# Who fetches the expert tiles, and five smaller moves in a two-layer graph and mixture-of-experts kernel

## The chip, the cores and the metric

The kernel runs on 1 core of one Trainium2 chip. The metric is the device time of one execution in microseconds (us), all inputs and outputs in device memory. The engines of the core are named PE (TensorE, matmuls), DVE (VectorE), ACT (ScalarE), POOL (GpSimd) and SP (SyncE, which here only issues DMAs).

## The reference

Everything is float32; N = 2048 rows, D = 256 columns. Four blocks add to `x`:

```python
x = x + gcn2(layernorm(x), adj)          # relu(A' (x W1) + b1), then A' (h W12) + b12, A' = d^-1/2 adj d^-1/2
x = x + layernorm_affine(moe0(layernorm(x)) + layernorm(x))   # 16 experts, 2 per row
x = x + relu(A'' layernorm(x) W)         # A'' = normalised adj + I
x = x + moe1(layernorm(x))               # 8 experts, 2 per row
# moe0: gate_e = softmax over experts, kept for the top 2
#   out = sum_e gate_e * (relu(x W1[e] + b1[e]) W2[e] + b2[e])         W1[e]: 256x1024, W2[e]: 1024x256
# moe1: gate_e = top-2 softmax, made to sum to 1; gelu for relu
```

A gate is never negative, so `gate * relu(h) = relu(gate * h)`.

## The kernel before

**Numbers.** A float32 matrix is split in a high part (`float32r`, written by ACT with a Copy) and the rest (`lo`, written by DVE or POOL as a difference); a product is then three matmuls, hi x hi, lo x hi and hi x lo.

**Stages, in order of time.** `gnn12` (0 to about 160 us) does the first graph block; `rows(0)` (to 283) ends it, norms every row, computes the gates and sends each row to the DRAM array `xs_d` twice, once for each of its two experts, in a region for each expert (`send`, POOL, an indirect DMA); `experts(0)` (to 632) runs the 16 experts; `combine` (to about 710) reads the sum back, norms it, adds it, norms again, turns and projects it with `Wg3` for the third block; `rows(1)` (to 820) and `experts(1)` (to the end) are as before with 8 experts.

**Experts.** The work is cut in tiles of 128 rows of one expert: 40 tiles in layer 0 and 36 in layer 1 in this run. The number of tiles and their experts are known only at run time, from `table`, which each engine reads for itself (`look`, `value_load`). The first 32 tiles run in a loop with 4 tiles in its body (after a few that stand before it), the others in loops that test whether the tile is used. Rows that fill up an expert's last tile are dummies: `expert_loads` on SP writes 128 dummy rows behind the last real row of each expert (16 or 8 DMAs, the "pads", each after a `value_load` of its place).

Each engine has its own program, in order, and they wait for each other by semaphores. In tile t PE does, in this order: `x_t(t+2)` turns the rows of tile t+2, `down(t-1)` the second product of the tile before (24 matmuls), `h_t(t)` turns the hidden rows, `up(t+1)` the first product of the next (12 wide matmuls). ACT: the activation of `hrow` (2 halves), `x_hi(t+1)` (xThi, and a copy of the gates and row numbers to `side`), `fetch(t+3)` (reads the tile's place from `table`, waits until `side` of tile t+1 is copied, issues the DMA that brings `xg`), `hThi` (2 halves), `weigh(t-1)` (multiplies the result by its gate). DVE: bias to `hrow` (2 halves), `x_lo(t+1)`, `add_b2(t-1)`, `hTlo` (2 halves). POOL: `scatter(t-1)`, an indirect DMA that adds `y_sb` to the sum in DRAM; it waits until the scatter before has landed.

**Opening tiles.** The first tile of an expert opens it: in that tile the weights of the *next* expert are split, in between: ACT writes `w1hi` (2 instructions) after its fetch and `w2hi` (2) at its end, DVE writes `w1lo` (2) before `add_b2` and `hTlo`, POOL writes `w2lo` (2) in its code of the tile after. There is one raw buffer for W1 and one for W2: SP loads the W2 of the expert after next when both halves of `w2lo` are written (`w2_split`), and ACT waits for that load before its next `w2hi`. In layer 0 the tiles that open are 0, 3, 6, 8, 10, 12, 13, 16, 18, 21, 24, 26, 30, 33 and 35; in layer 1 (tiles counted from 0 again) 0, 3, 7, 12, 18, 23 and 28.

**Start of a stage of experts.** ACT waits for all sends, then fetches tile 0; then it waits for all pads (`pad_rest`), fetches tile 1 and only then writes `xThi` of tile 0. **Combine.** For each of 5 groups of row tiles: DVE takes the mean and variance of the sum (`stat(yacc)`), POOL raises to the power -1/2, DVE makes the shift, ACT norms, DVE scales and adds to `R`, takes the second mean and variance (`stat(R)`), POOL, DVE and ACT again (`normal3`, xn3), PE turns and projects, ACT and DVE write `Xhi` and `Xlo`. The lines that matter most:

```python
ins = act.activation(xn3[:, T % UB, :], R[:, T, :], ACT.Identity, bias=nshift[:, T:T + 1], scale=rstd[:, T:T + 1])
act.wait_ge(S(f"side{l}"), t - 1)      # in fetch, then the DMA of xg
pool.wait_ge(S(f"y_out{l}"), 16 * t)   # in scatter: all scatters before have landed
```

## Time and profile before

| what | value |
|---|---|
| median of 3 runs (lowest, highest) | 1113.5 us (1113.06, 1117.82) |
| the profiled execution: its time, its span | 1115.57 us, 1113.9 us |
| mean granted TensorE clock | 0.928 of full |
| PE busy | 939.4 us, 84% of the span |
| DVE, ACT, POOL busy | 619.0, 522.0, 387.4 us |
| DMA | 147.67 MB, mean 133 GB/s |

The profile is one execution taken by the hardware profiler; times in the trace count from its first instruction. "Idle before, releaser" is the time that an engine stood still before an instruction and whose semaphore ended it. A suffix q (ACTq, SPq) means the engine's sequencer, which issues DMAs and reads registers. Matmul times are modelled at their ends. The granted clock (PEclk) is 1.00 at 2.4 GHz and 0.50 at 1.2 GHz.

### The profile page before, as it was taken

What the parts mean: (1) busy time and instruction counts of PE and PEld (TensorE: products, weight loads), DVE (VectorE), ACT (ScalarE), POOL (GpSimd) and SP (SyncE); (2) the same over time, 40 slices, a digit from 0 to 9 for tenths busy, and PEclk for the clock granted to TensorE, in tenths of its full rate; (3) what the DMA queues carried; (4) which work ended last, traced back from release to release, by engine and by line L of the source; (5) the groups of instructions that cost most, each with busy time, mean ns of one, the idle gap of its engine ahead of it and who ended that gap; (6) DMA issues with size and microseconds to landing.
All of it is one profiled execution on the core that took longest, in us unless ns stands there. A gap on an engine that the chain in (4) does not pass through costs nothing.

```text
span 1113.9 us, 22822 instructions
## 1 busy us (share of the span) xinstructions
PE 939.4 (84%) x6022; PEld 833.0 (75%) x6023; DVE 619.0 (56%) x1348; ACT 522.0 (47%) x952; POOL 387.4 (35%) x360
## 2 busy tenths in 40 slices
PE   7899999996389879998998646899748999999995
PEld 6557789985278768887877535899728898898884
DVE  7744566787165544545545456578736555545442
ACT  5243444442165645556545235454416545545541
POOL 3010002365035444444344321336623343234321
PEclk9999999998599988998998968999959999999998
DMA  9800012223655665646456291512365445344221
GB/s 369 335 0 1 20 57 87 70 74 112 217 149 178 211 191 179 184 134 187 104 165 208 29 371 82 193 51 79 103 209 167 109 129 139 78 95 134 40 36 25
DMA packets 82893, 147.67 MB, mean 133 GB/s; under 512 B 7696, under 2 KB 66448, under 8 KB 78736
## 3 DMA queue, kind: packets, MB, share of 16 engines
q1 hardware_dynamic: 57008, 115.42, 29.4%
q0 software_dynamic: 14016, 19.41, 9.2%
q10 hardware_dynamic: 11808, 12.10, 3.7%
q8 instruction: 30, 0.49, 0.2%
q14 instruction: 31, 0.25, 0.1%
...
## 4 chain that ended last, share of the span: by engine, by line
PE 54%; DVE 15%; issue 8%; ACT 8%; DMA 5%; POOL 3%; ACTq 3%; SPq 2%; DVEq 1%; POOLq 0%
PE PS L1728 6%; PE PS L1730 5%; PE PS L1729 5%; PE PS L1701 5%; PE PS L1703 5%; PE PS L1702 5%; PE PS L1717 4%; PE PS L1467 3%; DMA xg<-xs_d 3%; DVE hTlo L1388 2%; PE PS L1520 2%; PE PS L1525 2%; POOL powers L450 2%; PE PS L1521 2%; PE PS L1481 2%
## 5 line engine op out<-in xcount | busy, mean ns | idle before, releaser
L1728 PE MATMUL PS<-w2hi,hThi 128*128 (+1 forms) x608 | 186.9, 307 | 34.5 <-DVE hTlo L1388 33.6
L1730 PE MATMUL PS<-w2hi,hTlo 128*128 (+1 forms) x608 | 180.6, 297 | 0.0
L1729 PE MATMUL PS<-w2lo,hThi 128*128 (+1 forms) x608 | 180.4, 297 | 0.0
L1728 PEld LDWEIGHTS PS<-w2hi,hThi 128*128 128x128 f32 x608 | 125.0, 206 | 41.0 <-issue 40.7
L914 ACT ACTIVATE hrow<-hrow 128x512 f32<-128x512 f32 x152 | 93.0, 628 | 123.7 <-DVE hrow L1374 123.3
L1701 PE MATMUL PS<-w1hi,xThi 128*128 (+1 forms) x312 | 131.9, 423 | 18.9 <-DVE xTlo L1351 14.6
L1520 PE MATMUL PS<-Xhi,Uhi 128*128 128x256 f32 x512 | 130.1, 292 | 11.7 <-ACT Uhi L671 7.8
L1374 DVE TENSOR_TENSOR hrow<-PS,b_bc 128x512 f32<-128x512 f32 x152 | 101.4, 687 | 63.0 <-PE PS L1703 43.1
L1044 DVE TENSOR_TENSOR Ulo<-AT,Uhi 128x1024 fp32r<-128x1024 f32 x86 | 105.0, 1227 | 53.6 <-ACT Uhi L671 53.2
L569 POOL TENSOR_TENSOR w2lo<-raw,w2hi 128x1024 f32 (+1 forms) x44 | 113.1, 2790 | 49.3 <-issue 49.3
L929 ACT ACTIVATE hThi<-PS 128x512 fp32r<-128x512 f32 x152 | 82.1, 592 | 97.8 <-PE PS L1717 97.8
L1729 PEld LDWEIGHTS PS<-w2lo,hThi 128*128 128x128 f32 x608 | 125.2, 206 | 0.0
L1521 PE MATMUL PS<-Xlo,Uhi 128*128 128x256 f32 x512 | 125.2, 283 | 0.0
L1730 PEld LDWEIGHTS PS<-w2hi,hTlo 128*128 128x128 f32 x608 | 125.1, 206 | 0.0
L1703 PE MATMUL PS<-w1hi,xTlo 128*128 (+1 forms) x312 | 125.1, 401 | 0.0
L1702 PE MATMUL PS<-w1lo,xThi 128*128 (+1 forms) x312 | 124.1, 398 | 0.0
L1388 DVE TENSOR_TENSOR hTlo<-PS,hThi 128x512 fp32r<-128x512 f32 x152 | 97.7, 684 | 20.4 <-ACT hThi L929 20.0
L1520 PEld LDWEIGHTS PS<-Xhi,Uhi 128*128 128x128 f32 x512 | 97.6, 191 | 14.8 <-issue 9.9
L450 POOL TENSOR_TENSOR powers<-to_pow,half 128x1 f32<-128x1 f32 (+2 forms) x46 | 52.6, 1144 | 145.4 <-DVE to_pow L1077 93.5
L671 ACT ACTIVATE Uhi<-AT 128x1024 fp32r<-128x1024 f32 x86 | 88.8, 1049 | 22.0 <-PE PS L1482 14.0
L1521 PEld LDWEIGHTS PS<-Xlo,Uhi 128*128 128x128 f32 x512 | 97.8, 191 | 0.1
L561 POOL DMA_INDIRECT acc_d<-y_sb,idx_use x40 | 65.4, 1634 | 88.5 <-ACT y_sb L902 71.8
...
## 6 DMA issues: line engine op xcount, KB each, us to landing
raw<-in_L_ffn_W_dram SPq DMA_DIRECT2D x48, 1024.0 KB, 5.2
AT<-in_adj_dram SPq DMA_DIRECT2D x32, 1024.0 KB, 14.6
...
```

The lines of the kernel that those rows point to most:

```text
L569: pool.tensor_tensor(w2lo[:, slot_w, 4 * q:4 * q + 4, :].rearrange("p a c d -> p (a c) d"), raw2[:, 4 * q:4 * q + 4, :], w2hi[:, slot_w, 4 ...
L1044: dve.tensor_tensor(unit_dst(Ulo[n % 2][:], n), unit_src(n), unit_dst(Uhi[n % 2][:].bitcast(F32), n), ALU.subtract).then_inc(S("alo"), 1)
L1374: dve.tensor_tensor(hrow[:, b * BANK:(b + 1) * BANK], PS[:, H_PS[b], :], bias, ALU.add).then_inc(S(f"h_biased{l}"), 1)
L1388: dve.tensor_tensor(hTlo[:, b * HCB:(b + 1) * HCB, :], PS[:, HT_PS[b], :].rearrange("p (c t) -> p c t", c=HCB), hThi[:, b * HCB:(b + 1) * ...
L1520: pe.matmul(PS[:, o_bank(l, m), 0:D], hi, Xhi[:, j, :], start=(j == 0), stop=False)
L1521: ins = pe.matmul(PS[:, o_bank(l, m), 0:D], hi, Xlo[:, j, :], start=False, stop=False)
L1701: pe.matmul(PS[:, H_PS[b], :], xThi[:, k, :], hi, start=(k == 0), stop=False)
L1702: pe.matmul(PS[:, H_PS[b], :], xThi[:, k, :], lo, start=False, stop=False)
L1703: ins = pe.matmul(PS[:, H_PS[b], :], xTlo[:, k, :], hi, start=False, stop=(k == KD - 1))
L1728: pe.matmul(yp, hThi[:, k, :], hi, start=(k == 0), stop=False)
L1729: pe.matmul(yp, hThi[:, k, :], lo, start=False, stop=False)
L1730: ins = pe.matmul(yp, hTlo[:, k, :], hi, start=False, stop=(k == HC - 1))
```

## The change

1. **Fetch.** The fetch of tile t+3 goes from ACT to POOL, at the start of POOL's code of tile t, ahead of `w2lo` and of `scatter(t-1)`. ACT keeps the fetches of tiles 0, 1 and 2. The copy to `side` goes from ACT to DVE (after `x_lo`). PE turns x one tile later: `x_t(t+1)` in tile t.
2. **Gate in layer 0.** DVE copies the tile's gate to `gate_col` ahead of the bias; ACT's relu takes it as its scale; DVE adds `gate * b2` in `add_b2`; `weigh` on ACT is dropped there. Layer 1 keeps it.
3. **First tiles.** SP loads the weights of expert 1 ahead of the pads; ACT waits for the pads of experts 1 to 3 alone (`pad_next`) ahead of tile 1; POOL waits for the others (`pad_rest`) ahead of its fetch of tile 4.
4. **Projection in combine.** xn3 is the centred row alone, `R - mean`; the factor rstd goes into `dsr = dis * rstd`, which scales `Xhi` and `Xlo` after the projection. `-mean` is written right after `stat(R)`.
5. **Filler on PE**, whose results nothing reads: 12 turns of the identity after `total`, 30 after `tabled` (both layers), and 5 matmuls of 512 columns in combine once the first variance of the sum is there.
6. DVE waits, ahead of its large addition to `R` at the start of combine, until POOL has passed its last scatter (`scattered`). `send` loses two waits that others imply.

ACT's program in layer 0, tile 1 (the first with a branch on "opens"), before: `hrow` is the activation, `raw` the loaded W1, `xg_131` the fetched tile.

```order
L914 ACTIVATE hrow<-hrow 128x512 x2
L895 ACTIVATE xThi<-PS 128x256
L897 ACTIVATE side<-xg_131 128x32
L878 TENSOR_LOAD table
L878 ISA x2
L881 ISA
L881 DMA xg_131<-xs_d 128x288
L924 REGISTER_ALU
L924 COMPARE_AND_BRANCH
L884 ISA
L885 ISA
L885 ACTIVATE w1hi<-raw_120 128x1024
```

The same place now:

```order
L926 ACTIVATE hrow<-hrow,gate_col 128x512 x2
L908 ACTIVATE xThi<-PS 128x256
L935 REGISTER_ALU
L935 COMPARE_AND_BRANCH
L897 ISA
L898 ISA
L898 ACTIVATE w1hi<-raw_122 128x1024
```

The copy to `side`, the register load from `table` and the DMA are gone from between xThi and w1hi. POOL's program in layer 0 from the scatter of tile 0 on, before:

```order
L561 DMA acc_d<-y_sb_136,idx_use 2176x256
L269 TENSOR_LOAD table
L269 ISA x2
L583 REGISTER_ALU
L583 COMPARE_AND_BRANCH
L567 ISA
L569 ISA
L569 TENSOR_TENSOR w2lo<-raw_121,w2hi 128x1024
```

and now, where a register load and the DMA of `xg` stand between the scatter and `w2lo`:

```order
L562 DMA acc_d<-y_sb_138,idx_use 2176x256
L568 TENSOR_LOAD table
L568 ISA x2
L570 ISA
L570 DMA xg_134<-xs_d 128x288
L271 TENSOR_LOAD table
L271 ISA x2
L592 REGISTER_ALU
L592 COMPARE_AND_BRANCH
L575 ISA
L577 ISA
L577 TENSOR_TENSOR w2lo<-raw_123,w2hi 128x1024
```

The diff, cut to its core:

```diff
@@ SP, expert_loads
                 sp.dma_start(b2_bc[:, 0, :], B2[l][0:1, :].to_broadcast([P, D])).then_inc(S("b_in"), 16)
+                load(1, 1)
                 sp.wait_ge(S("pads"), l + 1)
...
-                    sp.dma_start(xs_d[l][ds(row, P), :], dummy[:]).then_inc(S(f"pad_first{l}" if e == 0 else f"pad_rest{l}"), 16)
-                for e in range(1, 4):
+                    sp.dma_start(xs_d[l][ds(row, P), :], dummy[:]).then_inc(S(f"pad_first{l}" if e == 0 else f"pad_next{l}" if e < 4 else f"pad_rest{l}"), 16)
+                for e in range(2, 4):
                     load(e, e)
@@ POOL, send
-                pool.wait_ge(S("slots"), NBT * l + b + 1)
                 pool.wait_ge(S("gates"), NBT * l + b + 1)
-                pool.wait_ge(S("xn_r"), NT * l + n + 1)
@@ POOL, expert_moves
+                def fetch(pair, odd):
+                    t = 2 * pair + odd
+                    row = pool.value_load(table[0:1, 2, ds(t, 1)], min_val=0, max_val=E * REGION)
+                    pool.wait_ge(S(f"side{l}"), t - 1)
+                    pool.dma_start(xg[odd][:], xs_d[l][ds(row * P, P), :]).then_inc(S(f"xg{odd}_in{l}"), 16)
...
                 def tile(pair, odd, second=False):
+                    fetch(*tile_at(pair, odd, 3))
...
+                pool.wait_ge(S("routed"), l + 1)
+                pool.wait_ge(S(f"pad_next{l}"), 16 * 3)
+                fetch(1, 1)
+                pool.wait_ge(S(f"pad_rest{l}"), 16 * (E - 4))
                 tile(0, 1, second=True)
...
                 scatter(pair, 1)
+                pool.sem_inc(S("scattered"), 1)
@@ ACT, combine and experts
-                        ins = act.activation(xn3[:, T % UB, :], R[:, T, :], ACT.Identity, bias=nshift[:, T:T + 1],
-                                             scale=rstd[:, T:T + 1])
+                        ins = act.activation(xn3[:, T % UB, :], R[:, T, :], ACT.Identity, bias=nshift[:, T:T + 1])
...
-                    act.activation(side[:, ds((t % XB) * SIDE, SIDE)], xg[odd][:, D:RW], ACT.Copy).then_inc(S(f"side{l}"), 1)
...
-                                       func).then_inc(S(f"h_act{l}"), 1)
+                                       func, scale=gate_col[:, odd:odd + 1] if l == 0 else 1.0).then_inc(S(f"h_act{l}"), 1)
                     x_hi(t + 1, 1 - odd)
-                    fetch(*tile_at(pair, odd, 3))
...
-                        weigh(*tile_at(pair, odd, -1), e_before)
+                        if l == 1:
+                            weigh(*tile_at(pair, odd, -1), e_before)
...
-                act.wait_ge(S(f"pad_rest{l}"), 16 * (E - 1))
+                act.wait_ge(S(f"pad_next{l}"), 16 * 3)
@@ DVE
+                    if src is R:
+                        dve.tensor_scalar(nshift[:, tiles], mv[:, tiles, 0], -1.0, None, ALU.mult).then_inc(S("x_shift3"), 1)
...
+                def scale3(g, n):
+                    tiles = slice(*GROUPS[g])
+                    dve.wait_ge(S("cmb_rstd"), n)
+                    dve.tensor_tensor(dsr[:, tiles], dis[:, 1, tiles], rstd[:, tiles], ALU.mult).then_inc(S("scale3"), 1)
...
+                dve.wait_ge(S("scattered"), 1)
                 c.done(dve.tensor_tensor(R[:], R[:], gb_bc[:, 1, :].unsqueeze(1).to_broadcast([P, NT, D]), ALU.add))
...
+                    dve.tensor_copy(side[:, ds((t % XB) * SIDE, SIDE)], xg[odd][:, D:RW]).then_inc(S(f"side{l}"), 1)
...
+                        dve.wait_ge(S("gate_col"), t + 1)
+                        dve.scalar_tensor_tensor(y_sb[odd][:], b2, gate_col[:, odd:odd + 1], PS[:, Y_PS, 0:D],
+                                                 ALU.mult, ALU.add).then_inc(S(f"y_ready{l}"), 1)
@@ PE
                 pe.matmul(PS[:, bank, TOTAL_AT:TOTAL_AT + E], ones[:], Mcum[:, NBT, 0:E], start=True, stop=True).then_inc(S("total"), 1)
+                for n in range(12):
+                    pe.transpose(PS[:, XT0_PS[0], 0:P], ident, ident)
...
+                for n in range(30):
+                    pe.transpose(PS[:, XT0_PS[0], 0:P], ident, ident)
...
+                pe.wait_ge(S("cmb_vare"), 1)
+                for n in range(5):
+                    pe.matmul(PS[:, P3_PS[1], :], ident, Wg3[:].rearrange("p k d -> p (k d)"), start=True, stop=True)
...
-                    x_t(pair + 1, odd)
+                    x_t(*tile_at(pair, odd, 1))
```

## Rows read from the trace of the kernel before

**Rows 1.** Waits of PE, 300 to 635 us: in total, times, longest

```profile
PE PS L1728 <- DVE hTlo L1388: 21.0, 13, 2.5
```

**Rows 2.** Window of one tile: length, busy (count) PE, PEld, DVE, ACT, POOL, PEclk, DMA

```profile
470.03:476.75 6.72, 6.72 (x49) 6.17 (x47) 3.43 (x6) 3.14 (x7) 1.75 (x2) 1.00 0.46 85
```

**Rows 3.** Windows of the 14 opening tiles of layer 0 after its first

```profile
365.90:374.38 8.48, 6.98 (x49) 6.20 (x48) 5.32 (x8) 6.81 (x11) 3.41 (x3) 1.00 0.66 210
...
476.75:487.05 10.30, 8.46 (x49) 7.70 (x48) 5.51 (x8) 6.81 (x11) 4.29 (x4) 0.83 0.53 173
...
sum 143.22, PE 114.55 PEld 102.33 DVE 76.75 ACT 94.85 POOL 57.17; mean PE 8.18 PEld 7.31 DVE 5.48 ACT 6.77 POOL 4.08
```

**Rows 4.** Windows of the 6 opening tiles of layer 1 after its first: sum

```profile
sum 57.18, PE 46.15 PEld 41.47 DVE 33.02 ACT 40.73 POOL 22.08; mean PE 7.69 PEld 6.91 DVE 5.50 ACT 6.79 POOL 3.68
```

**Rows 5.** Windows of the 5 other tiles in which PE waited for xg: sum

```profile
sum 38.36, PE 34.89 PEld 30.48 DVE 17.65 ACT 16.02 POOL 12.24; mean PE 6.98 PEld 6.10 DVE 3.53 ACT 3.20 POOL 2.45
```

**Rows 6.** Timeline of opening tile 21: start, us, engine, line, what [idle before <-releaser]

```profile
475.23 0.36 ACT L895 ACTIVATE xThi<-PS 128x256 fp32r<-128x256 f32 x1
...
475.90 0.34 ACTq L881 DMA_DIRECT2D xg<-xs_d  x1
477.30 2.01 ACT L885 ACTIVATE w1hi<-raw 128x1024 f32 x2 [1.58 <-issue]
478.57 2.36 DVE L1345 TENSOR_TENSOR w1lo<-raw,w1hi 128x1024 f32 x2 [2.52 <-ACT w1hi L885]
481.19 1.28 DVE L1388 TENSOR_TENSOR hTlo<-PS,hThi 128x512 fp32r<-128x512 f32 x2
481.99 1.99 ACT L890 ACTIVATE w2hi<-raw 128x1024 f32 x2
```

**Rows 7.** Timeline of the tile after it, POOL

```profile
483.98 5.29 POOL L569 TENSOR_TENSOR w2lo<-raw,w2hi 128x1024 f32 x2
```

**Rows 8.** DMA issues of the page: count, KB each, median us to landing

```profile
raw<-in_L_ffn_W_dram SPq DMA_DIRECT2D x48, 1024.0 KB, 5.2
```

**Rows 9.** Timeline, start of the experts of layer 0

```profile
277.21 17.36 SPq L366 DMA_DIRECT2D xs_d<-dummy  x16
...
285.74 0.69 PE L1709 MATMUL PS<-ident,xg 128*128 128x128 f32 x2 [5.87 <-DMA xg<-xs_d]
...
297.34 0.38 ACT L895 ACTIVATE xThi<-PS 128x256 fp32r<-128x256 f32 x1 [23.78 <-issue]
...
298.24 0.80 PE L1701 MATMUL PS<-w1hi,xThi 128*128 128x512 f32 x1 [11.80 <-DVE xTlo L1351]
```

**Rows 10.** Timeline, start of the experts of layer 1

```profile
822.40 0.69 PE L1709 MATMUL PS<-ident,xg 128*128 128x128 f32 x2 [6.08 <-DMA xg<-xs_d]
```

**Rows 11.** Window of the first `up` of layer 1

```profile
826.00:831.30 5.30, 5.30 (x13) 3.78 (x13) 0.69 (x1) 1.91 (x2) 0.00 (x0) 0.50 0.98 328
```

**Rows 12.** Timeline, from experts to combine

```profile
632.64 4.42 DVE L1244 TENSOR_TENSOR R<-R,gb_bc 128x4096 f32<-128x4096 f32 x1
...
634.31 4.19 POOL L561 DMA_INDIRECT acc_d<-y_sb,idx_use  x1 [2.54 <-ACT y_sb L902]
...
652.64 1.09 ACT L752 ACTIVATE xn<-R,nshift,powers 128x256 f32<-128x256 f32 x2 [4.40 <-DVE nshift L1225]
...
671.22 1.82 POOL L450 TENSOR_TENSOR powers<-to_pow,half 128x4 f32<-128x4 f32 x1 [13.42 <-DVE to_pow L1216]
...
673.27 2.07 ACT L752 ACTIVATE xn<-R,nshift,powers 128x256 f32<-128x256 f32 x4 [5.86 <-DVE nshift L1225]
```

**Rows 13.** Timeline of rows(1): two sends beside additions on DVE

```profile
760.20 0.99 POOL L498 DMA_INDIRECT xs_d<-xrA,slot  x1 [0.30 <-issue]
760.23 1.23 DVE L1044 TENSOR_TENSOR Ulo<-AT,Uhi 128x1024 fp32r<-128x1024 f32 x1
761.38 0.41 DVE L1073 TENSOR_TENSOR R<-R,u_sb 128x256 f32<-128x256 f32 x1
761.49 1.15 POOL L498 DMA_INDIRECT xs_d<-xrA,slot  x1 [0.30 <-issue]
```

More of the change, by code:

```diff
@@ L768, in s3_hi @@
                         act.activation(Xhi[:, T, :], PS[:, P3_PS[T // 2 % 2], (T % 2) * D:(T % 2 + 1) * D], ACT.Copy,
-                                       scale=dis[:, 1, T:T + 1]).then_inc(S("s3_hi"), 1)
+                                       scale=dsr[:, T:T + 1]).then_inc(S("s3_hi"), 1)
                 normal(0)
@@ L878, in fetch @@
                     row = act.value_load(table[0:1, 2, ds(t, 1)], min_val=0, max_val=E * REGION)
-                    if not isinstance(t, int) or t > 1:
+                    if t > 1:
                         act.wait_ge(S(f"side{l}"), t - 1)
-                    act.dma_start(xg[odd][:], xs_d[l][ds(row * P, P), :]).then_inc(S(f"xg{odd}_in{l}"), 16)
+                    act.dma_start(xg[odd][:], xs_d[l][ds(row * P, P), :]).then_inc(S(f"xg{odd}_first{l}"), 16)
                 def split1_dyn(e, k):
@@ L977, in experts @@
                 pair = act.value_load(last[0:1, l:l + 1], min_val=SURE[l] // 2 - 1, max_val=SURE[l] // 2 + RUN * RUNS[l] - 1)
-                weigh(pair, 1, E - 1)
+                if l == 1:
+                    weigh(pair, 1, E - 1)
                 for odd in range(2):
-                    act.wait_ge(S(f"xg{odd}_in{l}"), 16 * (pair + 3 - odd))
+                    act.wait_ge(S(f"xg{odd}_in{l}"), 16 * (pair + 1))
                     act.sem_inc(S("fetched"), 1)
@@ L1250, in combine @@
                 added(1)
-                shift_c(0, 3, "x_shift3")
-                shift_c(1, 4, "x_shift3")
+                scale3(0, 3)
+                scale3(1, 4)
                 loaded(2)
@@ L1358, in add_b2 @@
                         dve.wait_ge(S(f"y_out{l}"), 16 * (t - 1))
-                    dve.tensor_tensor(y_sb[odd][:], PS[:, Y_PS, 0:D], b2_bc[:, ds(slot, 1), :].rearrange("p a d -> p (a d)"),
-                                      ALU.add).then_inc(S(f"y_biased{l}"), 1)
+                    b2 = b2_bc[:, ds(e % 4, 1), :].rearrange("p a d -> p (a d)")
+                    if l == 0:
+                        dve.wait_ge(S("gate_col"), t + 1)
+                        dve.scalar_tensor_tensor(y_sb[odd][:], b2, gate_col[:, odd:odd + 1], PS[:, Y_PS, 0:D],
+                                                 ALU.mult, ALU.add).then_inc(S(f"y_ready{l}"), 1)
+                    else:
+                        dve.tensor_tensor(y_sb[odd][:], PS[:, Y_PS, 0:D], b2, ALU.add).then_inc(S(f"y_biased{l}"), 1)
                 def tile(pair, odd, first=False, second=False, seen=None, ahead=False):
@@ L1368, in tile @@
                         (e, opens), (e_before, _) = seen or (look(dve, l, t), look(dve, l, t - 1))
+                    if l == 0:
+                        dve.wait_ge(S(f"side{l}"), t + 1)
+                        if not (first or second):
+                            dve.wait_ge(S(f"y_ready{l}"), t - 1)
+                        dve.tensor_copy(gate_col[:, odd:odd + 1], side[:, ds((t % XB) * SIDE + GATE - D + e, 1)]).then_inc(S("gate_col"), 1)
                     for b in range(HB):
@@ L1706, in x_t @@
                 def x_t(pair, odd):
-                    pe.wait_ge(S(f"xg{odd}_in{l}"), 16 * (pair + 1))
+                    if isinstance(pair, int) and 2 * pair + odd < 3:
+                        pe.wait_ge(S(f"xg{odd}_first{l}"), 16 * (pair + 1))
+                    else:
+                        pe.wait_ge(S(f"xg{odd}_in{l}"), 16 * (pair - 1 + odd))
                     for k in range(KD):
```

21 lines of the change are left out of this document (11 added, 10 removed).

## The prediction

> **What bounds the kernel now.** I read the waits of PE first, because PE is busy 84% of the span, then windows of single tiles, then the timeline of one tile that goes well and one that does not. A regular tile takes 6.72 us, and PE is busy in all of it at full clock [rows 2]: nothing on other engines can shorten it. The stages of experts hold 40 + 36 = 76 tiles, so 511 us are matmuls at their floor. The loss is in tiles that open an expert: PE waits 13 times for the second hTlo in layer 0, 21.0 us in total, 2.5 at most [rows 1], and in windows the 14 opening tiles take 143.2 us, 49.1 more than 14 x 6.72 = 94.1 [rows 3]; the six of layer 1 take 57.2, which is 16.9 more [rows 4]; five other tiles, where PE waits for xg, lose 38.4 - 33.6 = 4.8 [rows 5].
>
> The reader is to see a second loss inside the first. Tile 8 takes 8.48: PE stands still 8.48 - 6.98 = 1.50 and the clock stays at 1.00. Tile 21 takes 10.30: 1.84 of stillness, and then the same work keeps PE busy 8.46 instead of 6.72, with a granted clock of 0.83 in the mean [rows 3]. So 1.84 us of waiting cost 3.58, and 1.50 cost 1.76.
>
> Why is hTlo late? In tile 21 ACT ends xThi at 475.59, sends the DMA of xg at 475.90 and starts w1hi only at 477.30, with the releaser "issue": it waited for its own sequencer, which had a copy, a register load, the DMA and a look at the table before it. DVE then starts w1lo at 478.57, and in its order hTlo comes after w1lo, at 481.19 to 482.47 [rows 6]. PE's 1.84 of stillness ended with it; had hTlo been 1.3 earlier, 0.5 would be left.
>
> **The change part by part.**
>
> *Fetch and side off ACT.* The copy of side, the register load and the DMA go from between xThi and w1hi. The span from 475.59 to 477.30 is 1.7; the look at the table and the branch stay, and can run while ACT still does xThi. I take 0.4 for what is left, so w1hi starts 1.3 earlier. The bounds are 0.3 (the DMA's own 0.34) and 1.7. In layer 0 0.35 is given back: relu reads its scale from a tile (two halves, and one more small DVE copy ahead of the bias), so the gain there is about 1.0. A gap of 1.84 becomes 0.5 in layer 1 and 0.9 in layer 0, and gaps of 2.5 (first tile of a pass of the loop) become 1.2 and 1.5. All are under the 1.50 to 1.84 between which the clock begins to fall, so the clock loss goes too. Layer 1: the six keep about 0.6 each, 3.6, which is 13.3 less than 16.9. Its experts have 3 tiles or more, so the next paragraph does not touch them. The first tile of each layer gains 1.3 as well: 2.6. The side copy on DVE lies in DVE's wait for w1hi (2.52 idle [rows 6]) and costs nothing.
>
> *Fetch on POOL: what is queued behind it.* The fetch of tile t+3 now stands ahead of w2lo in POOL's order, and it waits for side of tile t+1. Take an expert of 2 tiles, opened at t, times from the start of tile t, which now takes 7.6. ACT can write w2hi at about 2.4 to 4.4, so w2lo could be done at 9. But POOL's code of tile t+1 first waits for side of t+2, which DVE writes after the bias and x_lo of its own tile t+1, at about 7.6; then comes the DMA. No plain DMA from POOL is in the trace: the nearest rows are its indirect DMAs of the same 128 rows, 0.99 [rows 13], after about 0.8 of dispatch, and ACT's 0.34 [rows 6] below it. I take 1.0 + 0.8, the row that is nearest. So w2lo runs from 9.4 for 5.29 [rows 7] to 14.7. Only then does SP load the next W2, 5.2 to landing [rows 8] and about 0.7 for the bias behind it: 20.6. ACT wants that W2 in tile t+2, which starts at 7.6 + 6.7 = 14.3, at 16.7. It is held 4, its activation of tile t+3 comes 2.4 too late for PE, and x_lo behind it another 0.8; with a clock that may fall once, 3.2 to 5. I take 4.2 for the tile after each expert of 2 tiles: 8, 10, 18, 26 and 35, together 21. Tile 12 has an expert of one tile, where PE also waits for w1lo: 5.4 (6.7 now, less 1.3). Tile 13 is behind it and waits for both w2lo and the W2 load: 7.3. The other seven keep 0.9: 6.3. Sum 40.0, against 49.1: layer 0 gains only 9.1 of its 49. Bounds: 14 x 0.9 = 12.6 kept if the load never holds (gain 36.5), and no gain at all at 5 to 6 per tile.
>
> *xg.* The DMA is asked for about as early as before and is needed one tile (6.72) later. The longest lag of POOL that I find is its 5.29 of w2lo. So the waits for xg go: 4.8, bounds 0 and 4.8 plus what of tile 35 (13.19) is such a wait.
>
> *First tiles.* In layer 0 x of tile 0 was turned at 286.43, but ACT wrote xThi at 297.34: it stood behind the 16 DMAs from SP, 277.21 to 294.57, 1.1 each, and their landing; up started at 298.24, 0.90 after xThi began [rows 9]. Now ACT waits for the pads of three experts, the fourth DMA, which lands before x. xThi at 286.5, up at 287.4: 10.8 earlier. The filler turns run in the wait before it and should leave the clock high: the first up of layer 1 took 5.3 at a clock of 0.50 [rows 11]; at full clock it is half. For layer 0 I take 2.0: 12.8. Layer 1: turned at 823.09 [rows 10], up could start at 824.1 instead of 826.0, 1.8, and 2.6 from the clock: 4.4. If the filler holds x up or the clock falls again in the 1.0 between turn and up: 12.6 for both rather than 17.2. POOL's fetch of tile 4 waits for the last pads, at about 296; PE needs that tile after 305, so this is hidden.
>
> *Combine.* xn3 no longer waits for POOL's power and the shift behind it. In group 2 the power starts at 671.22 and xn at 673.27 [rows 12]: 2.0. In group 0 xn comes at 652.64 behind the same two steps, with ACT idle for 4.40 and PE with nothing else: 2.0 again. In groups 3 and 4 PE is still in other matmuls when xn comes: nothing. The five filler matmuls may leave the clock high for the first projection (up to 2) or let it fall once more in a gap; I count nothing. 4.0, bounds 2 and 9.
>
> *scattered.* The last scatter took 4.19 beside DVE's addition of 4.42, which had begun 1.67 before it [rows 12]. Sends show who wins: with DVE 0.03 after POOL the send takes 0.99, as alone; with DVE 0.11 ahead of it, 1.15 [rows 13]. The new wait lets DVE go when POOL's sequencer has passed the DMA, some 0.1 us from POOL's own start: it can fall either way. Won, the scatter is 2.6 shorter and, without `weigh`, 1.0 earlier: 3.6. Lost, it ends 0.6 later. I take the middle, 1.5.
>
> The Trainium skill speaks to this in "SBUF — State Buffer", section "Who interferes with whom": a DVE instruction with two SBUF inputs contends with a GpSimd instruction that reads SBUF, and whoever starts first keeps the port. The 4.19 agrees. By it the sum would be 3.6 or -0.6 here, not the middle.
>
> **Sum.** 9.1 + 13.3 + 2.6 + 4.8 + 12.8 + 4.4 + 4.0 + 1.5 = 52.5. The profiled execution took 1115.6, so it would take 1063.1; the median of the runs is 2.1 lower: 1061.
>
> **The rivals.**
>
> *The W2 load holds nothing up.* If POOL's fetch costs little, or ACT has more slack than I count, layer 0 gains 36.5 instead of 9.1: 1034. For it: in the trace w2hi has a wait for its load in one tile only. Against: w2lo moves about 2 us later while tiles get 3 shorter.
>
> *The gaps stay above 1.8.* If the look at the table, not the fetch, is what w1hi waits for, the clock still falls in opening tiles; only xg, the starts and combine remain, 4.8 + 17.2 + 5.5 = 27.5: 1086. For it: "issue" names no instruction.
>
> *Slower: POOL becomes the bound.* A regular tile keeps POOL busy 1.75 [rows 2], and a scatter waits for the landing of the one before, some 2.2 after its descriptors. If each fetch took POOL 4.19, as the one DMA that DVE held up [rows 12], each tile would need 1.75 + 2.2 + 4.19 = 8.1 on POOL, and 20 times 5.29 for w2lo: 724 against 76 x 6.72 + 70.8 = 582. With the other gains of 23: 1113.5 + 142 - 23 = 1232. It decides from a fetch of about 2.6 us on. Against: DVE's long two-input instructions are rare in regular tiles.
>
> Beside it: the Trainium skill, "DMA: Bandwidth & Descriptors", section "SWDGE vs HWDGE vs iDMA", would leave plain transfers to SP or ACT and give GpSimd only what accumulates or casts. By that rule this part costs time, up to the 1232 above; no plain DMA from POOL is in this trace.
>
> *The change does nothing that counts*, since the late engine is DVE in any case: within 0.5%. The 10.8 at the start of layer 0 speak against it.
>
> **How the numbers follow.** Forecast 0.56 (its own range 1048 to 1076), load holds nothing 0.22, gaps stay 0.13, no change 0.03, slower 0.06. A measurement of this kernel tells about 0.5% from no change. The range runs from 1030, the first rival with combine at its better bound, to 1084, near the second. Faster 0.92, same 0.03, slower 0.05.
>
> **What would show it.** In opening tiles w1hi starts about 1.3 sooner after xThi, PE's wait for hTlo is under 1.5 and PEclk stays at 1.00: right for the first step. In tiles 8, 10, 18, 26 and 35 ACT waits for the load before w2hi and PE for hrow: right for the second; if these tiles take under 8, it was wrong. No wait of PE for xg. The first up at about 287.4, at a clock of 1.00. A last scatter of 1.57 or of over 4. The forecast is wrong if POOL's DMA of xg takes 2 us or more, or if PE waits for xg or w2lo in regular tiles.

## The result, and the profile after

| | before | changed |
|---|---|---|
| median of 20 runs (lowest, highest) | 1113.21 us (1110.44, 1122.62) | 1106.02 us (1096.57, 1114.66) |
| profiled execution: time, span | 1115.57, 1113.9 us | 1105.73, 1104.1 us |
| granted TensorE clock, mean | 0.928 | 0.947 |
| DVE, ACT, POOL busy | 619.0, 522.0, 387.4 us | 648.9, 502.0, 446.7 us |

The ratio of the times is 0.992, 95% interval 0.9895 to 0.9944: faster by 0.8%, where 1061 us (4.7%) was forecast, and outside the forecast's range of 1030 to 1084. The direction was right, the size was not.

Three windows of each kernel show the place: the first 39 tiles of layer 0, from there to the same point of layer 1, and 35 tiles of layer 1. Columns as in [rows 2]. Before:

```profile
304.62:624.42 319.80, 285.81 (x1796) 256.76 (x1795) 166.19 (x264) 177.69 (x335) 139.70 (x106) 0.94 0.56 166
624.42:832.88 208.46, 146.39 (x1054) 134.72 (x1053) 130.09 (x408) 88.75 (x158) 79.13 (x86) 0.86 0.41 146
832.88:1093.60 260.72, 243.55 (x1612) 220.59 (x1611) 136.17 (x224) 135.37 (x274) 93.16 (x82) 0.98 0.40 101
```

Changed:

```profile
297.10:626.84 329.74, 285.99 (x1797) 252.25 (x1796) 187.72 (x344) 164.20 (x257) 171.26 (x145) 0.95 0.54 161
626.84:832.31 205.47, 156.24 (x1103) 141.53 (x1102) 130.07 (x414) 85.73 (x153) 81.20 (x87) 0.89 0.42 149
832.31:1083.78 251.47, 241.91 (x1611) 217.66 (x1611) 145.13 (x261) 132.40 (x239) 116.88 (x117) 0.99 0.41 104
```

The start is 7.5 us shorter (12.8 forecast), layer 0 is 9.9 **longer**, the stage between 3.0 shorter (9.9), layer 1 9.2 shorter. By the forecast's terms layer 0 was to be 9.1 + 1.3 + 2.0 = 12.4 shorter (opening tiles, tile 0, two of the five tiles that waited for xg) and layer 1 13.3 + 1.3 + 2.8 = 17.4.

The opening tiles come out near the forecast in their sums. Over the 14 of layer 0 and the 6 of layer 1, which answer to [rows 3, 4], they are:

```profile
sum 137.52, PE 103.02 PEld 90.18 DVE 83.79 ACT 74.73 POOL 57.92; mean PE 7.36 PEld 6.44 DVE 5.98 ACT 5.34 POOL 4.14
sum 44.24, PE 41.81 PEld 37.11 DVE 32.43 ACT 34.55 POOL 18.17; mean PE 6.97 PEld 6.19 DVE 5.41 ACT 5.76 POOL 3.03
```

137.52 - 94.1 = 43.4 are left in layer 0 (forecast 40.0), and 44.24 - 40.32 = 3.9 in layer 1 (3.6). In opening tile 21, to be read beside [rows 6]:

```profile
482.83 2.01 ACT L898 ACTIVATE w1hi<-raw 128x1024 f32 x2 [0.16 <-issue]
484.11 2.36 DVE L1366 TENSOR_TENSOR w1lo<-raw,w1hi 128x1024 f32 x2 [0.89 <-ACT w1hi L898]
486.78 1.28 DVE L1420 TENSOR_TENSOR hTlo<-PS,hThi 128x512 fp32r<-128x512 f32 x2
488.19 0.35 PE L1770 MATMUL PS<-w2hi,hThi 128*128 x1 [0.46 <-DVE hTlo L1420]
```

The idle time before w1hi fell from 1.58 to 0.16, PE waits 0.46 instead of 1.84, and the tile takes 7.41 at full clock instead of 10.30.

What is new is long tiles where short experts follow each other, and longer tiles *behind* the opening ones. The waits of PE from 300 to 635, beside [rows 1]:

```profile
PE PS L1770 <- DVE hTlo L1420: 18.0, 13, 6.9
PE PS L1759 <- ACT hrow L926: 13.6, 6, 2.9
PE PS L1751 <- issue: 7.1, 6, 2.1
PE PS L1740 <- DVE w1lo L1366: 1.9, 1, 1.9
```

and three tiles of one bad stretch (7, 8 and 13):

```profile
348.25:358.99 10.74, 8.67 (x48) 7.61 (x47) 4.11 (x8) 3.82 (x7) 5.06 (x5) 0.84 0.41 101
358.99:371.94 12.95, 8.63 (x49) 7.64 (x47) 7.00 (x8) 4.52 (x7) 5.48 (x4) 0.87 0.68 222
...
409.17:429.03 19.86, 9.75 (x48) 8.45 (x47) 7.86 (x10) 6.18 (x10) 9.27 (x6) 0.74 0.54 170
```

The 24 other tiles of layer 0 (all but tile 0, tile 39 and the opening ones) went from 167.7 to 182.7 us. How it comes shows on POOL, from tile 6 on (starts at 340.80; w2hi of its expert ends at 344.78):

```profile
343.40 1.65 POOL L562 DMA_INDIRECT acc_d<-y_sb,idx_use  x1 [0.94 <-POOL idx_use L558]
344.53 1.12 POOL L570 DMA_DIRECT2D xg<-xs_d  x1
352.83 0.18 POOL L558 CAST idx_use<-side 128x1 int32 x1 [7.18 <-DMA acc_d<-y_sb,idx_use]
353.94 1.62 POOL L562 DMA_INDIRECT acc_d<-y_sb,idx_use  x1 [0.93 <-DVE y_sb L1384]
355.12 1.06 POOL L570 DMA_DIRECT2D xg<-xs_d  x1
356.35 4.73 POOL L577 TENSOR_TENSOR w2lo<-raw,w2hi 128x1024 f32 x2 [0.17 <-issue]
```

and on ACT, which needs in tile 8 the W2 that SP could load only behind that w2lo:

```profile
369.27 2.00 ACT L903 ACTIVATE w2hi<-raw 128x1024 f32 x2 [8.43 <-DMA b_bc<-in_L_ffn_b_dram]
371.18 1.32 ACT L926 ACTIVATE hrow<-hrow,gate_col 128x512 f32<-128x512 f32 x2
371.94 1.33 PE L1759 MATMUL PS<-ident,hrow 128*128 128x128 f32 x5 [2.25 <-ACT hrow L926]
```

From the end of w2hi to the start of w2lo it is 0.35 us in the mean over the 15 experts split in layer 0 before, and 5.5 now. ACT waits 43.8 us in layer 0 for the load ahead of w2hi.

Tile 13, the longest, shows two things more. The load of W1 stands behind that of W2 in SP's program, so w1hi is late as well; and the late w2lo now runs beside DVE's w1lo, which takes 4.51 us instead of 2.36 (4.15 in tile 8):

```profile
412.17 5.70 POOL L577 TENSOR_TENSOR w2lo<-raw,w2hi 128x1024 f32 x2 [0.65 <-issue]
413.17 2.00 ACT L898 ACTIVATE w1hi<-raw 128x1024 f32 x2 [3.47 <-DMA b_bc<-in_L_ffn_b_dram]
414.44 4.51 DVE L1366 TENSOR_TENSOR w1lo<-raw,w1hi 128x1024 f32 x2 [4.19 <-ACT w1hi L898]
420.67 0.55 PE L1770 MATMUL PS<-w2hi,hThi 128*128 x1 [6.93 <-DVE hTlo L1420]
```

### The profile page after: what moved, and what is told of

Read it like the earlier page. It is cut to its first block, busy times and chain, and to the rows that moved or that the text cites. A ratio compares the mean times of both kernels' runs of the same rounds, so it can differ in the third digit from the quotient of the medians.

```text
span 1104.1 us, 23054 instructions
## 1 busy us (share of the span) xinstructions
PE 954.4 (86%) x6112; PEld 838.3 (76%) x6113; DVE 648.9 (59%) x1471; ACT 502.0 (45%) x834; POOL 446.7 (40%) x436
## 4 chain that ended last, share of the span: by engine, by line
PE 37%; DMA 23%; DVE 11%; issue 10%; POOL 8%; ACT 6%; POOLq 2%; ACTq 1%; DVEq 1%; SPq 0%
DMA acc_d<-y_sb,idx_use 13%; DMA out_dram<-y_sb,idx_use 4%; POOL w2lo L577 4%; PE PS L1499 3%; PE PS L1740 3%; PE PS L1770 3%; PE PS L1741 3%; PE PS L1742 3%; PE PS L1771 2%; PE PS L1772 2%; DMA b_bc<-in_L_ffn_b_dram 2%; PE PS L1759 2%; PE PS L1552 2%; POOL powers L453 2%; PE PS L1557 2%
## 5 line engine op out<-in xcount | busy, mean ns | idle before, releaser
L1770 PE MATMUL PS<-w2hi,hThi 128*128 (+1 forms) x608 | 182.3, 300 | 24.5 <-DVE hTlo L1420 23.3
L1771 PE MATMUL PS<-w2lo,hThi 128*128 (+1 forms) x608 | 175.6, 289 | 0.0
L1772 PE MATMUL PS<-w2hi,hTlo 128*128 (+1 forms) x608 | 175.6, 289 | 0.0
L1770 PEld LDWEIGHTS PS<-w2hi,hThi 128*128 128x128 f32 x608 | 120.2, 198 | 32.8 <-issue 32.7
L1771 PEld LDWEIGHTS PS<-w2lo,hThi 128*128 128x128 f32 x608 | 120.3, 198 | 0.0
L1772 PEld LDWEIGHTS PS<-w2hi,hTlo 128*128 128x128 f32 x608 | 120.2, 198 | 0.0
L1372 DVE TENSOR_TENSOR xTlo<-PS,xThi 128x256 fp32r<-128x256 f32 x78 | 33.1, 425 | 130.9 <-ACT xThi L908 130.9
L453 POOL TENSOR_TENSOR powers<-to_pow,half 128x1 f32<-128x1 f32 (+2 forms) x46 | 52.7, 1146 | 141.3 <-DVE to_pow L1090 94.1
L577 POOL TENSOR_TENSOR w2lo<-raw,w2hi 128x1024 f32 (+1 forms) x44 | 105.5, 2416 | 10.5 <-issue 10.3
L570 POOL DMA_DIRECT2D xg<-xs_d x76 | 66.5, 874 | 90.2 <-DVE side L1374 79.1
```

The lines of the kernel that those rows point to most:

```text
L577: pool.tensor_tensor(w2lo[:, slot_w, 4 * q:4 * q + 4, :].rearrange("p a c d -> p (a c) d"), raw2[:, 4 * q:4 * q + 4, :], w2hi[:, slot_w, 4 ...
L1770: pe.matmul(yp, hThi[:, k, :], hi, start=(k == 0), stop=False)
L1771: pe.matmul(yp, hThi[:, k, :], lo, start=False, stop=False)
L1772: ins = pe.matmul(yp, hTlo[:, k, :], hi, start=False, stop=(k == HC - 1))
```

## The experiments

All times are medians; each ratio is to the kernel before, with its 95% interval. Beside the experiments the kernel before took 1113.7 to 1115.9 us, so times of different experiments compare to a few us. "Layer 0" and "layer 1" are the windows above, each from one trace.

**1. The fetch back on ACT, behind w1hi.**

```diff
# ACT, tile
+                    fetch(*tile_at(pair, odd, 3))     # behind w1hi, ahead of hThi
# POOL, tile
-                    fetch(*tile_at(pair, odd, 3))
```

> The changed kernel with one part moved back: ACT issues all fetches again, but behind w1hi and ahead of hThi instead of between xThi and w1hi; POOL issues none. Theory A (POOL's fetch, queued ahead of w2lo and of the scatter and on the scatters' own queue, is what makes w2lo late): w2lo starts about 2 us earlier in each expert, W2 lands in time, the 39 first tiles of layer 0 fall from 329.7 us to 290 to 300, the whole from 1106 to about 1070. Theory B (a scatter that is issued in the same moment as the load of W1, because the gate no longer passes through ACT and w1lo ends earlier, lands only when the load's burst is over, 9 to 10 us instead of 5, and POOL and DVE both wait for that landing): the long landings stay, layer 0 keeps at least 320 us in these tiles and the whole stays at 1095 to 1106.

Measured: 1114.87 us, 0.9997 (0.9979 to 1.0014); layer 0 321.0, layer 1 266.4. Neither theory. w2lo starts 1.25 us behind w2hi again, but PE waits 1.4 to 2.4 us for hTlo in the tiles behind the opening ones. What held it is shown in 7 and 12: ACT's fetch waits for a copy on DVE.

**2. The gate of layer 0 back on ACT.**

```diff
-  func, scale=gate_col[:, odd:odd + 1] if l == 0 else 1.0)
+  func, scale=1.0)                 # and weigh() in both layers, add_b2 without the gate
```

> The changed kernel with the gate of layer 0 back on ACT (weigh), so that a scatter comes again some 2 us after y is biased; the fetch stays on POOL. Theory A: nothing is gained, w2lo is as late, and the scatter comes 1 to 2 us later: 1104 to 1112. Theory B: scatters start about 2 us behind the load of W1 again and land in 5 to 6.6 us; tiles 7, 8, 10, 13 of layer 0 lose their waits of 2 to 7 us; layer 0 falls from 329.7 to about 310, the whole to about 1087.

Measured: 1108.15, 0.9881 (0.9848 to 0.9915); layer 0 329.3 against 329.7. Theory B got no support: scatters still landed after 9.0, 10.2 and 9.5 us in the places of the changed kernel's 9.1, 10.0 and 10.2, since POOL sent them no later. When y is ready doesn't matter while POOL lags.

**3. The load of expert 1 behind four pads.**

```diff
-                load(1, 1)
                 sp.wait_ge(S("pads"), l + 1)
                 for e in range(E):
+                    if e == 4:
+                        load(1, 1)
```

> The changed kernel with the load of expert 1's weights behind the first four pads instead of ahead of all of them; the other 12 pads follow it. If that load is what made the first pads land at 286.5 and x of tile 1 at 290.0, the pads land at about 282.5, up of tile 0 starts at about 287.5 instead of 291.7 and in layer 1 some 4 us earlier as well: 6 to 8 us in both layers, less what W1 of expert 1 comes too late for w1hi of tile 0 (0 to 2 us each): 1099 to 1103. If PE's clock is high at the first up (the filler ends closer to it) another 2 us each. If instead the queue of sends holds the fetch of tile 0, nothing moves: 1106.

Measured: 1108.81, 0.9913 (0.9879 to 0.9948). In its trace, the longest of its seven runs at 1114.5, tile 0 starts at 297.4, as in the changed kernel (297.1). The load, issued at 281.9 to 284.8, now met the fetch of tile 0, issued at 284.6 and landed at 291.1. The 1099 to 1103 that I expected did not come: the load met another transfer than the pads. That it costs the start is shown only in 8.

**4. w2lo ahead of the fetch on POOL.**

```diff
                     with pool.If(opens == 1):
                         for q in range(2):
                             split2_dyn(e, q)
                     pool.nop()
+                    fetch(*tile_at(pair, odd, 3))     # was the first statement of tile
                     scatter(*tile_at(pair, odd, -1))
```

> The changed kernel with POOL's code of a tile in another order: w2lo first, then the fetch, then the scatter (instead of fetch, w2lo, scatter). Theory A in its narrow form (the fetch's own time on POOL, and its wait for side, hold w2lo): w2lo starts 1.2 to 2.5 us earlier in each expert, and layer 0 gains 15 to 25 us: about 1085 to 1090. Theory B (w2lo waits for the landing of the scatter before, which is ahead of both): w2lo starts only 1.2 us earlier, layer 0 gains at most 8 us: 1098 to 1106.

Measured: 1089.14, 0.9757 (0.9736 to 0.9778); layer 0 301.4: 28 us from the order of two statements. w2hi to w2lo is 1.5 us, ACT's wait for the load 7.0 us in all, and the mean landing of a scatter 5.0 us (5.1 before, 5.5 in the changed kernel); landings of over 8 us are two, one before and four in the changed kernel. That the long ones come with the lag is not shown by this: in 7, without the lag, the mean is 5.4. And layer 1 went from 251.5 to 259.8. DVE and POOL in tile 8 of layer 1, behind an opening one:

```profile
865.11 3.81 DVE L1375 COPY side<-xg 128x32 f32 x1
868.85 0.41 DVE L1388 TENSOR_TENSOR y_sb<-PS,b_bc 128x256 f32<-128x256 f32 x1
869.18 1.27 DVE L1421 TENSOR_TENSOR hTlo<-PS,hThi 128x512 fp32r<-128x512 f32 x2
```

```profile
863.74 5.13 POOL L577 TENSOR_TENSOR w2lo<-raw,w2hi 128x1024 f32 x2
```

The copy that takes 0.17 alone lasts until w2lo ends, and y_sb and hTlo stand behind it. The Trainium skill, "SBUF — State Buffer", section "Who interferes with whom", lists a DVE copy among the operations that may take the port shared with GpSimd, where the second to come blocks in full; the 3.81 agrees.

**5. That order in layer 0 alone.**

```diff
+                    if l == 1:
                         fetch(*tile_at(pair, odd, 3))
```

> The changed kernel with w2lo ahead of the fetch on POOL in layer 0 alone; layer 1 keeps the changed order (fetch, w2lo, scatter). In the run with w2lo first in both layers the tiles of layer 1 took 259.8 us against 251.5 in the changed kernel. Theory C (where w2lo starts at once it runs beside DVE's copy to side, which then takes up to 4.2 us instead of 0.17 and holds y_sb and hTlo; in layer 1 the later w2lo avoids that, and experts of 3 tiles or more leave it time): layer 0 stays at 301 in its 39 tiles, layer 1 goes back to 251 to 252, the whole to 1079 to 1083. Rival (layer 1 is slower for another reason, such as its later start): 1087 to 1091.

Measured: 1078.61, 0.9686 (0.966 to 0.9713); layer 0 301.3, layer 1 251.0. As theory C had it, by the time even a little less.

**6. That order in tile 1 alone.**

```diff
+                    if not second:
                         fetch(*tile_at(pair, odd, 3))
```

> The changed kernel with w2lo ahead of the fetch in tile 1 of each layer alone (where POOL's fetch of tile 4 waited 6.5 us for side and held w2lo of the first expert by 4 us); all later tiles keep fetch, w2lo, scatter. Theory D (the lag starts there and sustains itself, since a scatter cycle of landing, index, send and w2lo is as long as a tile): layer 0 gains most of the 28 us: 1085 to 1092. Theory A' (every opening pays again, since the fetch of tile t+3 waits for side of tile t+1 each time): layer 0 gains 4 us or less: 1102 to 1106.

Measured: 1100.68, 0.9878 (0.9843 to 0.9914); layer 0 325.8, 4 less, and layer 1 246.4, 5 less, which I had not expected. In layer 0 each expert pays anew; the first one's delay is not what the rest inherit.

**7. w2lo first, and the copy to side on ACT behind w1hi.**

```diff
# POOL as in 4; DVE, x_lo
-                    dve.tensor_copy(side[...], xg[odd][:, D:RW]).then_inc(S(f"side{l}"), 1)
# ACT, tile, behind w1hi
+                    act.activation(side[...], xg[odd][:, D:RW], ACT.Copy).then_inc(S(f"side{l}"), 1)
```

> w2lo first on POOL in both layers, and the copy to side back on ACT, behind w1hi and ahead of hThi. Theory C: the copy on DVE waits out POOL's w2lo (0.17 us alone, up to 4.2 beside it); on ACT it takes 0.22 as in the kernel before; the waits of PE for hTlo in the tiles behind the opening ones (0.6 to 0.7 us in layer 0, 1.4 to 1.6 in layer 1, 12 and 5 tiles) go, layer 0 falls from 301.4 to about 292, layer 1 from 259.8 to about 252, the whole from 1089 to 1072 to 1076. Rival (other instructions of DVE are slowed by w2lo just as much, or ACT's copy delays hThi in opening tiles): 1085 to 1092.

Measured: 1069.17, 0.9599 (0.9575 to 0.9623); layer 0 295.4, layer 1 246.5. The waits for hTlo behind the opening tiles are gone: DVE's copy cost 6.0 and 13.3 us here.

**8. A mark on POOL's own queue, and the load behind more pads.**

```diff
-                pool.sem_inc(S("scattered"), 1)
+                pool.memset(spare[:], 0.0).then_inc(S("scattered"), 1)
# SP
+                    if e == (8 if l == 0 else 6):
+                        load(1, 1)
```

> The changed kernel with two edits in stages that do not touch: (1) scattered is raised by a small memset of POOL behind the last scatter, so by POOL's own queue, when the scatter's descriptors are written, and not by its sequencer; (2) the load of expert 1's weights stands behind 8 pads in layer 0 and 6 in layer 1. If DVE's large addition is what made the last scatter of layer 0 take 5.78 us, it takes 1.6 now, lands 4 us earlier, and the stage between the layers is 3 to 4 us shorter. If the load's burst is what made the fetches of the first tiles land late (x of tile 1 at 291), tile 0's own first up starts at about 287.5 in layer 0 instead of 291.7 and about 822.5 + 1 instead of 826.6 in layer 1: 3 to 4 us each. Whole: 1094 to 1098, plus what layer 0's tiles vary by. If neither holds: 1106.

Measured: 1102.3, 0.9878 (0.9844 to 0.9912). The end of layer 0 in the changed kernel, where DVE begins 0.10 ahead of POOL, beside [rows 12]:

```profile
637.45 4.43 DVE L1265 TENSOR_TENSOR R<-R,gb_bc 128x4096 f32<-128x4096 f32 x1 [2.07 <-POOLq L623]
637.55 5.78 POOL L562 DMA_INDIRECT acc_d<-y_sb,idx_use  x1 [3.92 <-issue]
```

and with the mark:

```profile
635.63 1.58 POOL L563 DMA_INDIRECT acc_d<-y_sb,idx_use  x1 [3.58 <-issue]
636.69 0.63 POOL L624 MEMSET spare<- 128x1 f32 x1
637.42 4.42 DVE L1266 TENSOR_TENSOR R<-R,gb_bc 128x4096 f32<-128x4096 f32 x1 [3.98 <-POOL spare L624]
```

The scatter lands 4.2 us sooner after tile 39's start (14.6 for 18.7), as expected. In layer 0 the first up starts at 289.95 instead of 291.67, and at full clock:

```profile
289.95 0.50 PE L1741 MATMUL PS<-w1hi,xThi 128*128 128x512 f32 x1 [0.93 <-DVE xTlo L1373]
...
290.29 0.39 PE L1742 MATMUL PS<-w1lo,xThi 128*128 128x512 f32 x1
```

Tile 0 starts at 293.14: 4.0 sooner. In layer 1 the load came 0.9 ahead of ACT's fetch, which landed after 6.6 us instead of 2.2, and took back what the mark gave: the stage between stayed at 205.5. So the whole missed the 1094 to 1098 that I expected.

**9. All of these together**; the load also waits until the fetches of tiles 0 and 1 have landed.

```diff
+                        sp.wait_ge(S(f"xg0_first{l}"), 16)
+                        sp.wait_ge(S(f"xg1_first{l}"), 16)
                         load(1, 1)
```

> All that the runs so far point to: w2lo ahead of the fetch on POOL, side on ACT behind w1hi, scattered raised by POOL's own queue, and the load of expert 1's weights behind 8 pads (6 in layer 1) and behind the landing of the fetches of tiles 0 and 1. Measured apart so far: 1069 for the first two; 3.4 to 4 us for the start of layer 0; 4.2 us for the last scatter, of which 2.6 were left at the last Xlo; in layer 1 the load was issued 0.9 us ahead of ACT's fetch, which then landed in 6.6 us instead of 2.2. Theory (the load's burst holds the first fetches): in layer 1 x of tile 0 is turned at once after it lands in 2.2 us, and the stage between is 6 to 8 us shorter than 209.7. Sum: 1069 - 3.6 - 7 = about 1058 (1055 to 1062). Rival (W1 of expert 1 then comes too late for w1hi of tile 0 and gives it back): 1063 to 1067.

Measured: 1065.35, 0.9568 (0.953 to 0.9606), its profiled execution 1061.1. Layer 0 294.9, the stage between 200.7 (209.7 in 7), layer 1 248.8. The stage gained 9.0, a little more than expected; the median lies 7 us over the sum and its runs spread from 1061 to 1080. The time is that of the rival, and ACT does wait for the late load in tile 0, 0.95 us in layer 0 and 1.4 in layer 1; the rest and the spread I can't explain.

**10 to 12. From that kernel: without the filler; the gate back on ACT; the fetch on ACT.**

```diff
# 10
-                for n in range(30):
-                    pe.transpose(PS[:, XT0_PS[0], 0:P], ident, ident)   # and the 12 and the 5
# 12, ACT, behind w1hi and the copy to side
+                    fetch(*tile_at(pair, odd, 3))
```

> The same kernel without the filler on TensorE (12 + 30 turns in each layer, 5 matmuls in combine). If the filler is what keeps TensorE's clock up until the first up, the first up of each layer takes 5.3 us at 0.50 again instead of about 3, and the first turn and projection of combine run at half clock: 2.3 us in each layer and 1 to 2 in combine, 5 to 6 us slower than with it. If the clock does not depend on it, or falls anyway in the waits between: within 1 us of it.

> The same kernel with the gate of layer 0 back on ACT (weigh). In the changed kernel this moved layer 0 by 0.5 us of 330, which was held by POOL. Where POOL does not hold, by my step (0.35 us in each opening tile, given back by relu's scale and the copy) layer 0 gets 0.35 x 14 = 5 us faster without the gate in relu; by the other reading (y is ready 2 us earlier, and the scatter with it, so that landings are waited for less) it gets up to 10 us slower. Equal within 2 us if neither is on the path of PE.

> The same kernel, but the fetch on ACT, behind w1hi and the copy to side, which ACT itself has just written; POOL issues no fetch. With the fetch on ACT and the copy on DVE the kernel took 1114.9, with TensorE waiting 1.4 to 2.4 us for hTlo in the tiles behind the opening ones, because ACT waited there for the copy which DVE held beside w2lo. If that wait was the whole loss, this kernel is as fast as the one with the fetch on POOL, or up to 5 us faster (POOL's 0.6 to 1.1 us each are gone): 1053 to 1060. If a fetch on ACT costs hThi its time even so (0.35 for the DMA and about 1 for the register load in each tile), PE waits 0.5 to 1 us more for hTlo in 20 opening tiles: 1068 to 1078.

Measured: without filler 1063.25, 0.9521 (0.9503 to 0.9539); gate on ACT 1066.5, 0.9544 (0.9518 to 0.9569); fetch on ACT 1057.77, 0.9502 (0.9478 to 0.9526). The first is not slower than 9 (1065.35): the filler buys nothing that the times show. The traces say why: ahead of the first turn of x PE stood still for 2.97 us behind the filler and for 6.14 without it, and in both the first up of layer 0 ran mostly at half clock, 5.3 and 5.2 us until tile 0. In 8, where the filler ended 1.6 us before the first up, it ran at 1.00 and took 3.2. The second equals 9 in its time; its layer 0 took 301.4 against 294.9. But 9 and 10, whose programs for these tiles are the same, took 294.9 and 299.1, so that windows of single traces tell nothing under some 4 us, and a few us for the gate stay open. The third has the lowest time of all, and its tiles are as those of 9 (layer 0 297.4, layer 1 247.1): with the copy to side on ACT too, the fetch loses nothing there. What cost in experiment 1 was ACT's wait for a copy that DVE held.

**13 and 14. The kernel before with the copy and the fetch behind w1hi; and with x turned one tile later as well.**

```diff
# ACT, tile (13 and 14)
                     x_hi(t + 1, 1 - odd)               # no longer copies side
-                    fetch(*tile_at(pair, odd, 3))
...                                                    # w1hi
+                    beside(t + 1, 1 - odd)            # the copy to side
+                    fetch(*tile_at(pair, odd, 3))
# PE, tile (14)
-                    x_t(pair + 1, odd)
+                    x_t(*tile_at(pair, odd, 1))
```

> The kernel before with one edit: on ACT the copy to side and the fetch stand behind w1hi instead of ahead of it. x is turned where it was, so a fetch has 2.3 us less until its turn. By my first step w1hi starts 1.3 us earlier after xThi and PE's waits for hTlo fall from 1.5 to 2.5 us to 0.4 to 1.2; but in an opening tile the fetch is issued at about 3.7 and lands at 6.5 to 8, where PE wants it at 7.4. Theory (the place is what counts, and the later turn is needed for it): waits for xg of 0.5 to 2 us in half of the tiles behind opening ones, 20 to 25 us gained and 8 to 15 given back: 1098 to 1106. Rival (xg lands in time): 1088 to 1094.

> As the one above, and x turned one tile later, as in the changed kernel. No wait for xg. Theory (the fetch need not leave ACT): layer 0 at 297 to 302 in its 39 tiles and layer 1 at 247 to 252, as in the last kernel, so 1113.7 - 20 - 11 = about 1083 (1078 to 1088). Rival (the gate in relu or another part of the change is needed for it): layer 0 at 308 or more: above 1090.

Measured: 1088.45, 0.9759 (0.9727 to 0.9791), and 1080.09, 0.9678 (0.965 to 0.9705). PE's waits in layer 0 of the first:

```profile
PE PS L1713 <- DMA xg<-xs_d: 18.4, 11, 7.1
PE PS L1713 <- issue: 5.1, 6, 2.5
PE PS L1732 <- DVE hTlo L1392: 1.7, 4, 0.4
```

and of the second:

```profile
PE PS L1713 <- issue: 7.6, 8, 2.5
PE PS L1732 <- DVE hTlo L1392: 7.6, 10, 2.3
...
PE PS L1713 <- DMA xg<-xs_d: 0.4, 1, 0.4
```

18.4 us of waits for xg stand in the first, more than I expected, and 0.4 in the second. In its time the first still came at the rival's 1088: layer 0 fell to 302.9 and layer 1 to 249.3, so what the place gives is more than my 20 to 25. The second's stages:

```profile
305.12:600.01 294.89, 274.15 (x1796) 244.52 (x1795) 166.92 (x265) 181.23 (x335) 141.17 (x106) 0.98 0.60 181
600.01:812.45 212.44, 150.71 (x1052) 138.40 (x1051) 129.97 (x408) 88.06 (x156) 79.15 (x86) 0.83 0.40 142
812.45:1059.06 246.61, 239.44 (x1612) 216.40 (x1612) 136.61 (x225) 139.48 (x275) 94.68 (x82) 1.00 0.42 108
```

294.9 and 246.6: two moves of a few lines give in both layers all that the best kernels above have. POOL's fetch, DVE's copy and the gate in relu add nothing to the tiles that these windows can show.

**15. The changed kernel with the copy alone on ACT.** The edit is the one of 7, with POOL's order as changed.

> The changed kernel with the copy to side back on ACT behind w1hi, and POOL's order as changed (fetch, w2lo, scatter). If POOL's order alone makes the lag of layer 0, its 39 tiles keep 320 us or more: the whole 1096 to 1106. If the copy on DVE is the larger cause, they fall to 305 or less: 1080 to 1085.

Measured: 1096.74, 0.9848 (0.9816 to 0.9881); layer 0 315.8, layer 1 249.9. Layer 0 fell between the two ends I gave: of 34.3 us between the changed kernel and experiment 7, 13.9 go with the copy and 20.4 with the order. Taken the other way round they are 28.3 for the order and 6.0 for the copy. Both are causes in layer 0, and there each makes the other worse. In layer 1 it is not so: the copy costs 1.6 us with the changed order (251.5, 249.9) and 13.3 with w2lo first (259.8, 246.5), since w2lo that starts at once meets it.

## Why the prediction was wrong, step by step

- **Fetch and side off ACT: right.** w1hi 1.4 us sooner, PE's gaps 0.4 to 0.5 in layer 0 (0.9 forecast, since the 0.35 for relu's scale was not to be seen), 1.2 and 1.5 at the loop's starts, no clock loss; layer 1's openings 12.9 of 13.3. But the gain came from the place, not from the engine (14, 12).
- **Fetch on POOL ahead of w2lo: the mechanism right, its size not; this is the step that failed.** w2lo 5.0 us behind w2hi was forecast, 5.5 came; ACT is held before w2hi in the tiles named and in 12 and 13, up to 10.2 us where I had 4. I priced each expert from a fresh start, and only in opening tiles: 40.0 there (43.4 measured) and nothing in the 24 others, which got 15.0 us longer. The experts opened in tiles 6, 8, 10, 12 and 13 follow each other: POOL enters each with the scatter of the one before still to do, SP issues the load of W1 only behind the late load of W2, and w1lo and w2lo slow each other. Tile 13 took 19.9 where I had 6.7 + 7.3. Putting w2lo first gave 28.3 us back (4): 21.9 in the opening tiles and 6.5 in the others. Of the 15.0 in the others another 6.9 went with the copy (7).
- **The 43.4 for 40.0 are partly luck.** With w2lo first the opening tiles keep 21.6 us, not the 12.6 that I had for a load that never holds, and the order costs 21.9 there, not 27.4: two misses that offset each other. Single tiles are far off: 18 keeps 1.8 where I had 4.2, and 13 keeps 13.1 for 7.3.
- **The place on ACT, and a rule.** The Trainium skill's "DMA: Bandwidth & Descriptors", section "SWDGE vs HWDGE vs iDMA", which would leave plain transfers to SP or ACT, pointed the right way, though not by the DMA's own cost, 0.87 us on POOL in the mean: 12 against 9 is at best 0.7%, and the place in the order is what cost.
- **The bound for the clock did not hold.** I read from [rows 3] that it falls from a stillness between 1.50 and 1.84 us on. In the changed kernel PE waited 2.52 us until 529.93 and the granted clock stayed at 1.00 in the 4 us behind it; it waited 0.71 and 1.35 in tile 7 and the clock fell to 0.50 behind 354.53. The length of one wait does not decide it. That the gaps of opening tiles which no load held were at most 1.50, at a clock of 1.00, came as forecast.
- **"The side copy on DVE costs nothing": wrong.** It lies in DVE's wait for w1hi in opening tiles, but there is one in every tile, and behind an opening one it meets w2lo: up to 2.3 us in the changed kernel, 4.2 with w2lo first; 6 to 14 us in layer 0 (7, 15). The tiles of layer 1 that don't open an expert got 3.7 us longer instead of 4.1 shorter; with the copy on ACT and w2lo first they are 1.8 shorter than before (7).
- **xg: right.** PE's waits for it are 0.7 in layer 0, 6.9 before. But the later turn now waits 7.1 us there with the releaser "issue", 2.6 before, which I did not price.
- **First tiles: half.** The load of expert 1 ahead of the pads, of which I priced nothing, shared the DMA engines with them: the first pad took 8.5 us to land (1.8 in 8, where the load came later) and x of tile 0 was turned at 290.05, not at 286. The clock had fallen in that wait: up(0) took 5.4 us at 0.53. 7.5 of 12.8 in layer 0, about 1.0 of 4.4 in layer 1. With the load later, 11.5 in layer 0 (8).
- **Combine: right in size.** From the landing of the last scatter to the first turn it is 11.3 us instead of 13.2, and 2.6 more are gained to the last Xlo: 4.5 for 4.0.
- **scattered: lost.** The side of it that I priced at +0.6 came, at 2.4 us from tile 39's start to the landing: the scatter took 5.78 for 4.19 and started 0.8 later. The order that I left open stands in the trace: the semaphore of POOL's sequencer released DVE at 637.45, and the scatter began at 637.55. By the Trainium skill's rule quoted in the prediction the lost case follows from that head start of 0.10 us, and the trace agrees: before and after, the scatter ends 1.44 and 1.45 us behind DVE's addition. The same section, "Who interferes with whom", infers that such an addition does not stall the writing of descriptors; for this indirect DMA the two measurements say that it is held.
- **The sum.** 42.6 us were missed in the profiled execution: 22 in layer 0's tiles, 7 in the stage between, 8 in layer 1, 5 at the start. Of the rivals, "the gaps stay" gave the nearest time (1086), but its mechanism is not the one seen. "POOL becomes the bound" is the one that came nearest in kind: not by a fetch of 2.6 us, but by what the fetch waits for. (The chances of the last line, 0.92 and 0.05, differ by 0.01 from those of the rivals added up.)
